# Pass 0 of a fused linear-attention layer: k transposed to token-major by DMA instead of by TensorE

**Profile.** The page is one execution under the profiler, slowest core; times in us unless marked ns, Lnnn a source line. Parts: engine busy times, 40 slices in busy tenths (PEclk is TensorE's granted clock), DMA queues, the critical chain, the costliest instruction groups (busy, mean ns, idle before and its releaser), DMA issues.

```text
span 2327.9 us, 45904 instructions; the slowest of 8 cores (2315.6 to 2327.9 us)
## 1 busy us (share of the span) xinstructions
PE 2275.1 (98%) x15242; PEld 1217.6 (52%) x15242; DVE 1363.5 (59%) x2734; ACT 710.1 (31%) x1252; POOL 837.4 (36%) x768
## 2 busy tenths in 40 slices
PE   5999999999999999999999999999999999999998
PEld 2445555434469455544448755554445955554443
DVE  5225777756663577755565367766556357775434
ACT  3135555314400344422220144432220034441000
POOL 0100000111148877400026877700014887740000
PEclk8999999999999999999999999999999999999999
DMA  8999677888756999969894777778896677775442
GB/s 204 195 222 210 135 180 179 182 229 222 184 104 101 125 147 148 189 174 244 226 186 65 103 107 111 111 159 227 223 217 118 89 109 110 110 147 143 154 156 80
DMA packets 268564, 368.05 MB, mean 158 GB/s; under 512 B 169520, under 2 KB 169520, under 8 KB 260144
## 3 DMA queue, kind: packets, MB, share of 16 engines
q0 software_dynamic: 63808, 159.42, 39.1%
q1 hardware_dynamic: 185088, 172.01, 30.8%
q10 hardware_dynamic: 19440, 33.69, 6.3%
HBM read 402.78 MB, written 50.33 MB: 195 GB/s over the span
## 4 chain that ended last, share of the span: by engine, by line
PE 93%; DMA 3%; ACT 1%; DVE 1%; issue 1%; DVEq 0%; POOL 0%; ACTq 0%; SPq 0%; POOLq 0%
PE pj L1498 44%; PE pj L1572 25%; PE pj L1565 10%; PE pj L1515 10%; PE px L1662 1%; ACT xys L838 1%; DMA ring<-w_v 1%; PE pa L1644 1%; DMA y<-xys 1%; PE po L1681 1%; PE po L1678 1%; DMA stg<-x 0%; DMA ktok<-sgs 0%; DVE bst L1047 0%; DMA xys<-x 0%
## 5 line engine op out<-in xcount | busy, mean ns | idle before, releaser
L1498 PE MATMUL pj<-ring,big 128*128 128x512 bf16 x4992 | 1093.7, 381 | 14.7 <-DMA ring<-w_v 6.5
L1498 PEld LDWEIGHTS pj<-ring,big 128*128 128x128 f16 (+1 forms) x4992 | 487.1, 98 | 598.5 <-issue 26.5
L1572 PE MATMUL pj<-big,ring 128*128 128x512 f16 x2688 | 608.2, 379 | 6.0
L1572 PEld LDWEIGHTS pj<-big,ring 128*128 128x128 bf16 x2688 | 253.2, 98 | 290.4 <-issue 14.6
L752 POOL DMA_DIRECT2D y<-xys x128 | 70.0, 547 | 804.6 <-DVE xys L1372 773.2
L917 ACT ACTIVATE sgs<-tf 128x512 bf16<-128x512 f32 x128 | 80.6, 629 | 514.0 <-DVE tf L1350 477.7
L1515 PE MATMUL pj<-big,ring 128*128 128x512 f16 x1024 | 230.8, 379 | 0.0
L1565 PEld LDWEIGHTS pj<-ring,big 128*128 128x128 f16 x4032 | 225.7, 98 | 1.8 <-issue 0.4
L1565 PE MATMUL pj<-ring,big 128*128 128x128 bf16 x4032 | 226.3, 219 | 0.3 <-issue 0.3
L838 ACT COPY xys<-pj 128x512 f32<-128x512 f32 x144 | 84.2, 584 | 408.0 <-PE pj L1572 408.0
L1364 DVE TENSOR_TENSOR to<-pj,brow 128x512 f32<-128x512 f32 x128 | 88.3, 690 | 185.3 <-PE pj L1498 185.1
(11 more groups left out here) (124 smaller groups left out, 2097.1 us busy)
## 6 DMA issues: line engine op xcount, KB each, us to landing
ring<-w_qk POOLq DMA_DIRECT2D x192, 256.0 KB, 6.8
stg<-w_f SPq DMA_DIRECT2D x32, 1024.0 KB, 7.4
xys<-x ACTq DMA_DIRECT2D x128, 256.0 KB, 5.1
y<-xys POOLq DMA_DIRECT2D x128, 256.0 KB, 5.7
xln<-x SPq DMA_DIRECT2D x28, 1024.0 KB, 8.1
ring<-wscf SPq DMA_DIRECT2D x48, 512.0 KB, 7.7
ring<-wsco SPq DMA_DIRECT2D x48, 512.0 KB, 7.3
ring<-w_vq POOLq DMA_DIRECT2D x72, 256.0 KB, 7.3
```

Source lines behind the costliest of these rows:

```text
L1498: last = tensor.matmul(bank[:, :], src(k, m), ring[c % 3][:, k * 512:(k + 1) * 512], start=(k == 0), stop=(k == NT - 1))
L1572: last = tensor.matmul(bank[:, :], weights(k), tokens(k, 0, 512), start=(k == 0 and fresh), stop=(k == 7), skip_group_check=add_on or k0 > ...
```

**Starting point.**

| | before |
|---|---|
| profiled execution, time | 2329.59 us |
| its span, slowest core | 2327.9 us (cores 2315.6 to 2327.9) |
| PE busy | 2275.1 us, 98% |
| DVE busy | 1363.5 us, 59% |
| ACT busy | 710.1 us, 31% |
| chain that ended last, by engine | PE 93%, DMA 3%, ACT 1%, DVE 1% |

**Task.**

```python
xn = layernorm(x)
q, k, v = xn @ Wq + bq, xn @ Wk + bk, xn @ Wv + bv      # per head
qf, kf = elu(q) + 1, elu(k) + 1
kv   = einsum('bnchd,bnche->bnhde', kf, v)              # per chunk: kf^T v
inter = qf @ (kv of all earlier chunks)
A     = causal(qf @ kf^T)                               # within the chunk
s = ((inter + A @ v) / (z_inter + z_intra + EPS)) @ Wo + bo
g = silu(layernorm(xn, ln_w, ln_b) @ ternary(W))        # ternary by mean(|W|)
y = x + s * g
```

**Change tried.** In pass 0 `scores` no longer transposes k, `k_tokens` is gone, and `transpose_k` is issued from SyncE's queue behind groups 2 and 3 of each head; `outer` waits for its DMA in every pass, and `ktok` has four buffers in use in pass 0 as well. The load of a weight piece for the ternary step is issued two groups later than before. The bf16 identity is no longer loaded.

```diff
             def transpose_k(p, n):
                 u, h, s = p * 32 + n, n // 2, n % 2
-                sync.wait_ge(s_kq, tile_place(p, h, s))
-                sync.wait_ge(s_kv, u - 3)
+                if p == 0:
+                    sync.wait_ge(s_kq, h * 4 + 2 + s + 1)
+                else:
+                    sync.wait_ge(s_kq, tile_place(p, h, s))
+                if u >= 4:
+                    sync.wait_ge(s_kv, u - 3)
                 sync.dma_start_transpose(
                     out=blocks(ktok[u % 4][:, :]),
                     in_=kbuf(p, h)[:, s * 512:(s + 1) * 512]
@@ ternary, SyncE
-                if t - 2 in TERN_AT and TERN_AT[t - 2] % 2 == 1:
-                    b = TERN_AT[t - 2] // 2
+                if t - 4 in TERN_AT and TERN_AT[t - 4] % 2 == 1:
+                    b = TERN_AT[t - 4] // 2
                     if b < 14:
                         load_piece(b + 18)
@@ SyncE's loop
                         if z:
                             transpose_out(unit(p, *z), p, *z)
+                    if p == 0 and QK0 <= i < FO0 and (i - QK0) % 4 >= 2:
+                        h, r = divmod(i - QK0, 4)
+                        transpose_k(p, h * 2 + r - 2)
@@ finish_qk, VectorE
                     if r < 2:
                         vector.wait_ge(s_out, u - 3)
+                    else:
+                        vector.wait_ge(s_kv, u - 3)
@@ VectorE
-            def k_tokens(u):
-                vector.wait_ge(s_kt, u + 1)
-                if u >= 2:
-                    vector.wait_ge(s_kv, u - 1)
-                vector.tensor_copy(ktok[u % 2][:, :], pxt[u % 2][:, 0:512]
-                                   ).then_inc(s_kft, 1)
@@ attention, VectorE
                 if a:
-                    u = unit(p, *a)
-                    k_tokens(u)
-                    mask(u)
+                    mask(unit(p, *a))
@@ scores, TensorE
-                if p == 0:
-                    if u >= 2:
-                        tensor.wait_ge(s_st, u - 1)
-                    for j in range(4):
-                        c0 = s * 512 + j * 128
-                        last = tensor.transpose(pxt[u % 2][:, j * 128:(j + 1) * 128],
-                                                k[:, c0:c0 + 128], identb[:, :])
-                    last.then_inc(s_kt, 1)
@@ outer, TensorE
-                if p == 0:
-                    tensor.wait_ge(s_kft, u + 1)
-                    tokens = ktok[u % 2]
-                else:
-                    tensor.wait_ge(s_ktd[u % 4], 16 * ((u - 32) // 4 + 1))
+                tensor.wait_ge(s_ktd[u % 4], 16 * (u // 4 + 1))
+                if u >= 2:
                     tensor.wait_ge(s_st, u - 1)
-                    tokens = ktok[u % 4]
+                tokens = ktok[u % 4]
```

More of the change, by code:

```diff
@@ L307, in build_nc @@
     wvq_in = nc.dram_tensor("w_vq", [NVQ, 128, 4096], F32, kind="ExternalInput")
-    identb_in = nc.dram_tensor("identb", [128, 128], BF16, kind="ExternalInput")
     maskb_in = nc.dram_tensor("maskb", [128, 128], BF16, kind="ExternalInput")
@@ L325, in build_nc @@
         xys = sb("xys", [128, 4 * 512], F32)
-        identb = sb("identb_s", [128, 128], BF16)
         identh = sb("identh_s", [128, 128], F16)
@@ L384, in build_nc @@
         pz = e_(nc.psum_tensor("pz", [128, 512], F32))
-        pxt = [t.ap().bitcast(BF16) for t in px]
         ptr = [t.ap().bitcast(F16) for t in px + [pa, po]]
@@ L416, in build_nc @@
         s_bmm = sem("bmm")
-        s_kt = sem("kt")
         s_a = sem("a")
@@ L443, in build_nc @@
         s_yd = sem("yd")
-        s_kft = sem("kft")
         s_am = sem("am")
@@ L978, in _ @@
             scalar.dma_start(out=identh[:, :], in_=identh_in[:, :]).then_inc(s_id, 16)
-            scalar.dma_start(out=identb[:, :], in_=identb_in[:, :]).then_inc(s_id, 16)
             scalar.dma_start(out=maskb[:, :], in_=maskb_in[:, :]).then_inc(s_ini, 16)
@@ L1735, in _ @@
             tensor.wait_ge(s_vini, 1)
-            tensor.wait_ge(s_id, 32)
+            tensor.wait_ge(s_id, 16)
             transpose_x(0)
@@ L1847 @@
         "lnb": colmajor16(L0_ffn_ln_b),
-        "identb": np.eye(128, dtype=ml_dtypes.bfloat16),
         "identh": np.eye(128, dtype=np.float16),
```

**Predicted.** The prediction took TensorE to bound the kernel where the change acts: 2329.6 us before, less 12.4 for removed transposes, plus 6 for late ones, gave 2323 us. Its range was 2308 to 2352 us in 8 of 10 cases.

**Effect.** The kernel now needs 0.84% more time.

The changed kernel took 2358.32 us (median of 4 runs, 2352.43 to 2372.29) and was slower than the kernel before by the ratio 1.0084, 95% interval 1.0044 to 1.0124. Two of the four executions of before were disturbed on a whole die and took 13 and 17% longer; the ratio leaves them out, so it isn't the quotient of the medians (that of before is 2494.85 us). The profiled execution took 2355.69 us, its slowest core, 3, 2353.9 us (cores 2326.3 to 2353.9).

What follows compares the result with a forecast made beforehand.

Steps and rivals of the forecast that it cites:

- TensorE bounds the stage: Pass 0's q/k stage: TensorE is busy nine tenths or more of every slice, so work removed there shortens the run.
- Removed: 12.4 us of TensorE: Between 165 and 440 us: 128 transposes of k, holding TensorE for 12.4 us, go away and come off the time.
- Only the tail of the transposes for the first halves of the heads: Pass 0, k's DMA before the outer product: four of 16 first halves late by 1 to 2 us, about 6 us.
- The load of 1 MB, moved two groups later, brings no wait: Ternary weight load in pass 0: still lands some 10 us before it is read, so no wait is expected.
- The strongest way to end slower: Pass 0: busy DMA engines and queued loads make 14.3 us landings usual; 99 us lost, 2416 us; chance of slower 0.10.

**Why the prediction was wrong.**

The main cause of the measured outcome: in pass 0 every second head's last k is transposed by DMA at the moment when the next weight chunk's load begins, released by the same TensorE group, and that load holds the DMA engines. (A piece of the gate's weights, 1 MB, that stands ahead in the transposes' own queue adds to it.) A transpose that lands in 2.4 us at best then takes up to 20.4 us, with 13 us to be had. TensorE waits 10.9 to 26.1 us in all by core, 100.2 of the eight cores' 142.5 us for such second halves, and behind the longer waits it runs at half clock for some microseconds. Shown: with those weight loads cut to 1/32 of their columns the waits are gone on all eight cores, though the 1 MB pieces still stand ahead, and the stage of the q and k products takes 251.5 us, where it took 258.2 before and 262.5 to 285.5 after. The kernel before with the same cut gained nothing (0.9988, 0.9948 to 1.0028).

Point by point:

- *TensorE bounds the stage, and what it no longer issues comes off the end unless it has to wait.* Right: without the waits the stage is shorter on every core by the same 6.7 us.
- *Removed: 12.4 us of TensorE.* Too large by nearly two. The figure was the busy time of the transposes, but matmuls overlap the ones behind them in the pipeline, and a group of them is worth the time from its start to the next one's. Before, at one place:

```profile
308.90 0.39 PE L1637 MATMUL px<-identb_s,kh 128*128 128x128 bf16 x4
...
309.12 0.39 PE L1644 MATMUL pa<-qh,kh 128*128 128x128 bf16 x4
```

  Four transposes are 0.39 us busy but hold up the next work by 0.22 us; 32 times 0.22 is 7.0 us, and the stage without waits was 6.7 us shorter. The Trainium skill ("TensorE: Matmul & The Clock Gate", section "Wait — 56ns, not 53.3ns?") has 55.6 ns from start to start for 128 columns at full clock; four of them are 0.22 us, as here.
- *Only the tail of the transposes for the first halves of the heads (512 tokens each, 9.3 us to be had) comes late, four of 16 by 1 to 2 us, 6 us in all.* This is the step that failed: it put the second halves at nothing. The first halves did cost 5.3 us a core on average, two of 16 late by 2.5 us, near the 6 us forecast, and that is in part luck, as nearly half of these waits were for the very first half, beside the chunk load with which the stage begins. The second halves, with 13 us to be had, cost 12.5 us a core; on the slowest core all but the first of the eight waits in the stage were theirs, 1.4 to 5.2 us each. The forecast took the landings of the later passes as a spread from which any transpose might draw, though their worst, 14.3 us, was over the second halves' 13.1 us too. They are no such draw: which one is slow is set by what else begins at that moment, here the chunk load, every two heads. The line on which it could have been seen was in the code before: the chunk's load waits for the group that yields the k.
- *The clock* was not in the sum. On core 3 the stage is 34.0 us longer than with the thin weights (285.5 against 251.5); 25.2 us of that are waits within the stage, and most of the other 8.8 us must have gone while TensorE ran slow, as its mean granted clock there was 0.96; no run takes the two apart. On core 1, with no wait over 2.1 us and the clock at 1.00, the same difference is 10.9 us for 9.3 us of waits.
- *The slowest core counts.* The waits were 10.9 us on one core and 26.1 us on another in the same execution; a sum for a typical core is too low for a time taken as the largest of eight.
- *The load of 1 MB, moved two groups later, brings no wait.* TensorE waits for none, but VectorE does, 1.9 to 4.9 us on each core between 270 and 440 us, where it had 0 to 1.3 us before; and a transpose behind the load is held up by it. For the time it made no difference: with the load put back to its old place the kernel took as long (ratio to the kernel before 1.0091, with the load moved 1.0084), but TensorE then waited more for first halves and less for second ones.
- *The strongest way to end slower* named the right thing, busy DMA engines making the worst landing usual, but priced it at 99 us, with all 32 halves late; it was seven to nine of them by core, and some 20 us of time (0.84% of 2330). The time, 2358 us, lay 6 us above the range given.

Some 3 us of a core's mean loss, 19.6 us of span against 16.3 us of stage, lie outside the stage and weren't traced. On core 4 one wait of 12.6 us for `ktok<-kh` came in the second pass, where the change does nothing.

**What to carry to other kernels.**

When work moves from a compute engine to a DMA, look up what other DMA is released by the same event and what stands ahead in the same queue, and take the landing time beside these, not the median of quieter stretches. Price what a pipelined engine saves by start to start, not by its busy time. Where an engine at full clock is made to wait, add what it loses at the lower clock behind the wait, and take the core on which the waits are longest.

**What the runs showed of the hardware that was not expected.**

- Two queues share the DMA engines about packet for packet: 299 to 318 with long weight packets, 1075 to 1087 with short ones. A transpose made of many 256-byte packets therefore slows from 2.4 us to some 12 us (an estimate: 540 packets at 45 a microsecond) beside a load of long packets, and what stands ahead of it in its own queue comes on top: issued behind a load of 1 MB, a transpose was got by TensorE 17.3 us later beside the weights, and 7.9 us later without them. Shorter packets in the weight load raised the transposes' rate threefold (45 to 136 a microsecond) but brought no time.
- After a wait of 4.5 us TensorE's granted clock was 0.50 (1.2 GHz) for at least 4 us of full work, and a group of 16 matmuls took 5.64 us in place of 3.62 us. On the core with no wait over 2.1 us the clock stayed at 1.00.
